# Reordering four pieces of one software-pipelined turn: variance, squares, second norm, last scores

**Trace summary.** The page is one execution under the profiler, slowest core; times in us unless marked ns, Lnnn a source line. Parts: engine busy times, 40 slices in busy tenths (PEclk is TensorE's granted clock), DMA queues, the critical chain, the costliest instruction groups (busy, mean ns, idle before and its releaser), DMA issues.

```text
span 542.1 us, 11823 instructions
## 1 busy us (share of the span) xinstructions
PE 513.6 (95%) x4698; PEld 242.6 (45%) x4698; DVE 420.2 (78%) x711; ACT 370.6 (68%) x663; POOL 143.1 (26%) x156
## 2 busy tenths in 40 slices
PE   5999999999999999999999998989899999999994
PEld 4534455544554554554554543344333333333331
DVE  6438989958968968978978968994478888866674
ACT  1668779769869869869869869865545555455550
POOL 9400111140150150150160161240123132332120
PEclk9999999999999999999999999998999999999998
DMA  3440000000000000000000000000002122121212
GB/s 71 92 101 2 1 23 1 2 23 2 1 23 2 1 23 2 1 24 2 1 2 1 1 2 1 1 2 1 1 2 40 26 34 39 22 40 21 40 21 44
DMA packets 41145, 10.03 MB, mean 19 GB/s; under 512 B 39669, under 2 KB 39837, under 8 KB 41085
## 3 DMA queue, kind: packets, MB, share of 16 engines
q1 hardware_dynamic: 39941, 8.32, 8.5%
q0 software_dynamic: 768, 0.69, 0.6%
q10 hardware_dynamic: 376, 0.21, 0.2%
HBM read 4.62 MB, written 4.59 MB: 17 GB/s over the span
## 4 chain that ended last, share of the span: by engine, by line
PE 58%; DVE 31%; issue 5%; ACT 4%; DMA 1%; ACTq 0%; DVEq 0%
PE QB L1297 10%; PE TB L1041 9%; PE TB L880 8%; PE TB L1049 5%; DVE AT L1440 5%; PE QB L1049 4%; DVE M L1622 3%; PE QB L958 3%; DVE U L1409 3%; PE QB L931 2%; PE TB L958 2%; PE TB L862 2%; PE QB L951 2%; ACT LF_UT L687 2%; DVE V L1681 2%
## 5 line engine op out<-in xcount | busy, mean ns | idle before, releaser
L880 PE MATMUL TB<-U,w2T 64*64 64x512 f32 x896 | 148.4, 599 | 0.5 <-ACT U L564 0.5
L564 ACT ACTIVATE U<-TB 128x512 f32<-128x512 f32 x176 | 96.2, 601 | 33.9 <-PE TB L862 33.5
L804 ACT ACTIVATE E<-TB,bn_t 128x512 f32<-128x512 f32 x106 | 67.1, 684 | 63.3 <-PE TB L1041 63.3
L862 PE MATMUL TB<-X,w_in 42*64 42x512 bf16 x512 | 75.8, 382 | 4.5 <-DMA X<-x_parts_by_row 3.0
L1041 PE MATMUL TB<-XN,fw 64*64 64x512 f32 x512 | 70.7, 599 | 1.5 <-ACT E L572 1.5
L880 PEld LDWEIGHTS TB<-U,w2T 64*64 64x64 f32 x896 | 52.0, 134 | 39.1 <-issue 14.2
L1409 DVE TENSOR_SCALAR U<-TB 128x512 f32<-128x512 f32 x80 | 52.4, 684 | 15.1 <-PE TB L862 15.1
L931 PE MATMUL QB<-XC_IS,wproj 64*64 64x512 f32 x384 | 60.3, 598 | 1.5 <-ACT LI L696 1.0
L1297 PE MATMUL QB<-E,fwo 64*64 64x512 f32 x216 | 56.0, 590 | 0.8 <-DVE E L1753 0.8
L1297 PE MATMUL QB<-E,fwo_sw 64*64 64x512 f32 x216 | 55.2, 590 | 0.0
L497 POOL TENSOR_TENSOR IK<-NN,M 128x512 f32<-128x512 f32 x16 | 20.1, 1275 | 120.2 <-DVE NN L1673 120.2
(11 more groups left out here) (260 smaller groups left out, 960.4 us busy)
## 6 DMA issues: line engine op xcount, KB each, us to landing
result<-V SPq DMA_DIRECT2D x64, 64.0 KB, 1.8
X<-x_parts_by_row SPq DMA_DIRECT2D x45, 48.0 KB
XN<-in_ffn_v SPq DMA_DIRECT2D x2, 256.0 KB, 4.8
XN<-in_ffn_g SPq DMA_DIRECT2D x2, 256.0 KB, 8.2
x_parts_by_row<-XN SPq DMA_DIRECT2D x3, 112.0 KB, 2.8
fw<-in_ffn_W POOLq DMA_DIRECT2D x2, 128.0 KB, 3.8
XN<-in_x SPq DMA_DIRECT2D x1, 224.0 KB, 2.8
X<-x_parts_by_row ACTq DMA_DIRECT2D x3, 48.0 KB
```

Source lines behind the costliest of these rows:

```text
L564: nc.scalar.activation(U3[:, 2 * j:2 * j + 2, 1:T + 1], rowsof(TB[j][:, :]), ACT.Relu)\
L804: nc.scalar.activation(H1[(N_AHEAD + i) % 2][:, k, :], TB[k][:, :], ACT.Relu, bias=bn_t[:, 0, p:p + 1]).then_inc(b["h1"], 1)
L862: mm = pe.matmul(TB[j][half[out_half], :], w_in[D * r:D * r + KA, 0, :], XB[D * r:D * r + KA, buf, 512 * j:512 * j + 512], start=(k == 0), ...
L880: pe.matmul(TB[j][half[r ^ (j in SWAPPED[k, late])], :], w2T[half[r], D * r:D * r + D], U3[half[r], 2 * j:2 * j + 2, 2 * down:2 * down + T ...
```

**Starting point.**

| | before |
|---|---|
| median of 3 runs | 548.57 us (545.21 to 549.11) |
| the profiled execution | 543.99 us, span 542.1 us |
| TensorE busy | 513.6 us, 95% |
| VectorE busy | 420.2 us, 78% |
| ScalarE busy | 370.6 us, 68% |
| GpSimd busy | 143.1 us, 26% |
| one full turn, 233.63 to 274.33 us | 40.70 us: PE 40.22, DVE 34.20, ACT 33.59, POOL 11.32 busy |

**Task.**

```python
# 1. mixer: eight recurrent steps in both directions
for _ in range(8):
    up   = relu(a + shift_r(up)   @ W2.T + b2)
    down = relu(a + shift_l(down) @ W2.T + b2)
h = relu(c + shift_r(up) @ W4.T + b4 + shift_l(down) @ W4.T + b4)
# 2. gated linear attention (mLSTM) on layernorm(h)
q, k, v, gates = projections of layernorm(h)
m' = max(lf + m, li);  i_s = exp(li - m');  f_s = exp(lf + m - m')
M = f_s * M + i_s * outer(v, k);  n = f_s * n + i_s * k
out = sigmoid(o) * (M q) / max(|n.q|, 1e-6)
h = h + out / rms(out) * norm_scale
# 3. eight dense experts on layernorm(h), weighted by a softmax
h = h + sum_e w_e * expert_e(layernorm(h))
```

**Change tried.** The variance of attention's norm, in full turns, is computed inside layer 1 beside the second pair, whose banks 2 and 3 are now both swapped there. ScalarE takes the squares of that norm ahead of the squares of the late group, and interleaves those with the relus. On VectorE the first half of the weighted values moves ahead of the carry, and the second norm's two products move from behind the values to between their halves; ScalarE computes the factor for them inside layer 7's relus. The last scores (6, 7) go ahead of layer 7 on TensorE.

```diff
--- before.py
+++ after.py
@@ -282,7 +282,7 @@
         ahead = {n: sem("ahead_" + n) for n in ("l1_mm", "h1", "l2_mm", "h2")}
 
         SWAPPED = {(k, late): (1, 3) for k in range(1, 8) for late in (False, True)}
-        SWAPPED[3, True] = (1, 2, 3)
+        SWAPPED[1, True] = SWAPPED[3, True] = (1, 2, 3)
         turned = {(j, k, late): sum(j in SWAPPED[i, late] for i in range(1, k)) % 2
                   for j in range(4) for k in range(1, 9) for late in (False, True)}
 
@@ -559,7 +559,7 @@
 
             def relu(it, k, js=range(4)):
 
-                for j in js if k in ON_ACT else (0, 2):
+                for j in js if k in ON_ACT else [j for j in js if j % 2 == 0]:
                     act.wait_ge(s["mix_mm"], 32 * it + 4 * k + j + 1)
                     nc.scalar.activation(U3[:, 2 * j:2 * j + 2, 1:T + 1], rowsof(TB[j][:, :]), ACT.Relu)\
                         .then_inc(s["relu_a"], 1)
@@ -646,7 +646,7 @@
                     act.wait_ge(s["hr_out"], 2 * l + h + 1)
                     nc.scalar.activation(SQL[:, hs(h)], HR[:, hs(h)], ACT.Square).then_inc(s["sqo_out"], 1)
 
-                if late:
+                if late and not full:
                     squares(0)
                     if not last:
                         squares(1)
@@ -661,12 +661,17 @@
                     squares(1)
                 if last_late:
                     ahead_h2(5)
-                if mix:
+                if full:
+                    relu(it, 1, (0,))
+                    squares(0)
+                elif mix:
                     relu(it, 1)
                 if att:
                     if not plain:
                         after(act, s["oe_out"], 2 * a)
                     for h in range(2):
+                        if full and h == 1:
+                            relu(it, 1, (2,))
                         act.wait_ge(s["var_mm"], 2 * a + h + 1)
                         nc.scalar.activation(RS_FS[:, hs(h)], QB[2 + h][:, :], ACT.Ln, bias=TOK_EPS)\
                             .then_inc(s["rs_ln"], 1)
@@ -676,7 +681,11 @@
                             .then_inc(s["rs_out"], 1)
                 if last:
                     ahead_h1(1)
-                if mix:
+                if full:
+                    relu(it, 2, (0,))
+                    squares(1)
+                    relu(it, 2, (2,))
+                elif mix:
                     relu(it, 2)
                 if att and plain:
                     att_plain(a, ga)
@@ -764,7 +773,11 @@
                     ahead_h1(4)
                     ahead_h2(3)
                     ahead_h1(5)
-                if mix:
+                if full:
+                    relu(it, 7, (0, 1))
+                    second_factor()
+                    relu(it, 7, (2, 3))
+                elif mix:
                     relu(it, 7)
                 if it == 1:
                     row_deviations()
@@ -772,8 +785,6 @@
                     for h in range(2):
                         act.wait_ge(s["ut_mm"], 2 * a + h + 1)
                         nc.scalar.activation(LF_UT[:, hs(h)], QB[h][:, :], ACT.Identity).then_inc(s["ut_out"], 1)
-                    if full:
-                        second_factor()
                     act.wait_ge(s["ut0_mm"], a + 1)
                     nc.scalar.activation(UT0[:, :], QB[2][:, :], ACT.Identity).then_inc(s["ut0_out"], 1)
                 if att:
@@ -883,7 +894,13 @@
             def layer(it, k, buf, late, beside=None):
 
                 for p in range(2):
-                    if p == 1 and late and k == 3:
+                    if p == 1 and beside and k == 1:
+                        for h, j in enumerate((2, 3)):
+                            beside(h)
+                            bank_sum(it, k, j, late)
+                            inputs(k, j, buf, late)
+                        continue
+                    if p == 1 and beside:
                         for h, j in enumerate((3, 2)):
                             beside(h)
                             bank_sum(it, k, j, late)
@@ -1095,14 +1112,17 @@
                     pe.wait_ge(s["den_sq"], 2 * G - 1)
                     pe.transpose(QB[0][0:1, 0:P], wide_f[:, 0:1], ident[:, :]).then_inc(range_mm, 1)
                     ahead_step(6)
-                if mix:
-                    layer(it, 1, buf, late)
-                if att:
-                    for h in range(2):
-                        pe.wait_ge(s["sq_out"], 2 * a + h + 1)
-                        if not plain:
-                            after(pe, s["hr_out"], 2 * a + h - 1)
-                        same_half(QB[2 + h], mean_mat, SQ[:, hs(h)], s["var_mm"])
+                def variance(h):
+                    pe.wait_ge(s["sq_out"], 2 * a + h + 1)
+                    if not plain:
+                        after(pe, s["hr_out"], 2 * a + h - 1)
+                    same_half(QB[2 + h], mean_mat, SQ[:, hs(h)], s["var_mm"])
+
+                if mix:
+                    layer(it, 1, buf, late, variance if full else None)
+                if att and not full:
+                    for h in range(2):
+                        variance(h)
                 if last:
                     pe.wait_ge(s["den_sq"], 2 * G - 2)
                     ahead_step(1)
@@ -1120,7 +1140,7 @@
                     same_half(QB[2 + h], mean_mat, SQL[:, hs(h)], s["rms_mm"])
 
                 if mix:
-                    layer(it, 3, buf, late, rms)
+                    layer(it, 3, buf, late, rms if late else None)
                 if late and (plain or not mix):
                     for h in range(2):
                         rms(h)
@@ -1166,6 +1186,7 @@
                         mm.then_inc(s["var2_mm"], 1)
                 if full:
                     second_pair(it, 6, buf, late)
+                    scores(a, (6, 7))
                     first_pair(it, 7, buf, late)
                     project(a, l, 5, late)
                     second_pair(it, 7, buf, late)
@@ -1218,8 +1239,6 @@
                             pe.wait_ge(rec, J * REC + 2)
                             pe.matmul(QB[0][:, :], sel, K[:, hs(h)], start=True, stop=True)
                             pe.matmul(QB[1][:, :], sel, Q[:, hs(h)], start=True, stop=True).then_inc(bcast_mm, 1)
-                if full:
-                    scores(a, (6, 7))
                 if mix:
                     final(it, buf, late, *((turn_values, denominator) if att and not plain else ()))
                 if att and not plain:
@@ -1613,6 +1632,16 @@
                             .then_inc(s["q_out"], 1)
                 if mix:
                     relu(it, 4)
+                def weighted_value(h):
+                    dve.wait_ge(s["proj_mm"], 12 * a + 10 + h + 1)
+                    nc.vector.scalar_tensor_tensor(out=V[:, hs(h)], in0=QB[2 + h][:, :], scalar=col("bv"), in1=SQ[:, hs(h)],
+                                                   op0=ALU.add, op1=ALU.mult).then_inc(s["u_out"], 1)
+
+                def second_norm():
+                    for h in range(2):
+                        dve.wait_ge(s["rs2_out"], 2 * l + h + 1)
+                        nc.vector.tensor_tensor(xn2(gl, h), hh(gl, h), RSL[:, hs(h)], ALU.mult).then_inc(s["xn2_out"], 1)
+
                 def running_max(ns):
                     dve.wait_ge(s["decay0_out"], a + 1)
                     after(dve, s["nq_out"], 2 * a)
@@ -1664,6 +1693,8 @@
                         dve.wait_ge(s["e2_out"], 2 * a + h + 1)
                         dve.wait_ge(s["q_out"], 2 * a + h + 1)
                         nc.vector.tensor_tensor(MR[:, hs(h)], RS_FS[:, hs(h)], Q[:, hs(h)], ALU.mult).then_inc(s["qe_out"], 1)
+                    if full:
+                        weighted_value(0)
                     dve.wait_ge(s["carry_out"], a + 1)
                     dve.wait_ge(s["ik_out"], 2 * a + 2)
                     nc.vector.scalar_tensor_tensor(out=IK4[:, :, 1, 0:1], in0=carry[:, :].unsqueeze(2), scalar=math.exp(-REF),
@@ -1676,10 +1707,11 @@
                     relu(it, 6)
                 if att and not plain:
                     scores(a, range(6, 8))
-                    for h in range(2):
-                        dve.wait_ge(s["proj_mm"], 12 * a + 10 + h + 1)
-                        nc.vector.scalar_tensor_tensor(out=V[:, hs(h)], in0=QB[2 + h][:, :], scalar=col("bv"), in1=SQ[:, hs(h)],
-                                                       op0=ALU.add, op1=ALU.mult).then_inc(s["u_out"], 1)
+                    if full:
+                        second_norm()
+                    else:
+                        weighted_value(0)
+                    weighted_value(1)
                     for n in range(SB):
                         dve.wait_ge(s["u_out"], 2 * a + n // 2 + 1)
                         nc.vector.tensor_scalar(V0[:, C * n:C * n + C], V[:, T * n:T * n + C], lam[:, n:n + 1],
@@ -1688,10 +1720,8 @@
                     fold_columns()
                 if mix:
                     relu(it, 7)
-                if late and gl < G - 1:
```

(5 more changed lines are left out.)

**Outcome.** The edit cost 4.1% of the run time.

| | before | changed |
|---|---|---|
| median | 546.89 us (544.97 to 549.11, 4 runs) | 567.89 us (567.08 to 568.99, 4 runs) |
| ratio | | 1.0406, 95% interval 1.0364 to 1.0447 |
| profiled execution, span | 543.99 us, 542.1 us | 567.08 us, 565.3 us |
| mean granted clock of TensorE | 0.990 | 0.971 |

What follows compares the result with a forecast made beforehand. VectorE's chain to `V_UT` was taken to bound each full turn's end: about 1.8 us more, 0.5 us back, 1.3 us a turn, times six about 8 us, from 548.6 to 556.5 us; predicted 556 us, range 547 to 563.

Steps and rivals of the forecast that it cites:

- The main cause: End of each full turn: VectorE works nearly without a gap up to `V_UT`, so work put ahead of it moves the end.
- the cost of the products: Second norm's two products on VectorE ahead of `V_UT`: about 1.8 us more a turn.
- upper price: Second norm's two products on VectorE: about 2.2 us a turn if the collision with GpSimd's `IK` stays.
- undisturbed estimate: Second norm's two products on VectorE without GpSimd's work beside them: 1.25 us a turn.
- two prices: Second norm's products on VectorE: about 2.2 us a turn with the collision, 1.25 us undisturbed; about 1.8 us taken.
- The sum: Each full turn: about 1.8 us more, 0.5 us back, is 1.3 us; times six about 8 us.
- What could have turned it the other way: Products meet no GpSimd work or hide behind projection 5's wait; front gives 1.15 us plus 0.3 us: 545 us.
- The front: Variance beside layer 1's second pair, norm's squares earlier on ScalarE: projections start some 0.4 to 0.6 us earlier a turn.
- Moving the values and the scores: First half of values and last scores moved: only reorders work, given nothing; value's projection just in time, near 268.9.

**Why the prediction was right in direction and wrong in size.**

The forecast was 556 us, from 1.3 us more in each of the six full turns. Measured were 567.89 us; a turn in which the clock fell was 3.66 us longer, the one in which it did not 2.05 us.

**The main cause, forecast in kind.** VectorE makes `V_UT`, the scaled values, and TensorE waits for them at the end of each turn. The second norm's two products now stand on VectorE ahead of `V_UT`. The forecast had it right that VectorE's chain sets the end of the turn. With this move alone undone the kernel took 548.93 us instead of 567.89; with this move alone made (and the factor it needs) in the kernel before, 564.39 us instead of 545.95.

**The first step that failed: the cost of the products.** The forecast took about 1.8 us, between 1.25 us undisturbed and 2.2 us beside GpSimd's two products of `IK`. They cost 2.66 us. Its upper price had no reason: in the kernel before, the same two products had already taken 2.51 us beside GpSimd's work. When GpSimd was made to start after them they cost 1.2 us, so the undisturbed estimate was good and the collision is real; but then `V_UT` took 2.52 us instead of 0.86, and the kernel 570.85 us. By going halfway between its two prices the forecast allowed for a collision that goes away; in the one run that took it away from these products, it came back at `V_UT`. Under "SBUF: two separate sides" the Trainium skill's page "SBUF — State Buffer" says of the port pair shared by VectorE and GpSimd that for VectorE's operations in a two-port mode or with two inputs from SBUF it is "an **exclusive lock**, not a bandwidth split", which whoever starts first holds for the whole instruction. The traces agree as far as they go: the norm's products, with two inputs from SBUF, took 2.66 us for both beside `IK` and 1.2 us without it, and the value's product, with one input from SBUF and one from PSUM, 0.74 us in either case. Of the four `V_UT` products of a turn, about 0.27 us each when alone, two took 0.91 and 1.30 us when GpSimd's products, about 1.25 us each, ran beside them.

**The step that was missing: the clock.** The sum had no term for what a pause does to TensorE afterwards. A pause of 2.06 us was followed by a granted clock of 0.50 (1.2 instead of 2.4 GHz) from about 290.5 to 293.9 us in a turn looked at closely (worked out from windows of 1 us with 0.74 at the one edge, 0.56 at the other, and 0.50 between). In the traced execution this followed five of the six pauses, and what TensorE and ScalarE do behind the pause took about 1.6 us longer each time. With the pause filled by repeated transposes, and nothing else changed, the clock stayed at 1.00 in all six turns and the kernel took 558.30 us instead of 567.89: 9.6 us, nearly half of the loss. The Trainium skill's page "TensorE: Matmul & The Clock Gate", section "What's actually happening", says that the engine's recent activity sets this clock; the two runs agree. With 2.66 us for the products and the forecast's 0.5 us for the front, the sum without this term would have been 13 us, still 8 us short of the 21 us measured.

The kernel before already shows such a case behind the full turns. Here is TensorE's work with the pause of 2.32 us ahead of it, and a window of 4 us that begins 0.7 us into that work, with a granted clock of 0.57 (third figure from the end):

```profile
366.15 1.68 PE L951 MATMUL QB<-HH,center_mat 64*64 64x512 f32 x6 [2.32 <-DVE HH L1637]
366.83:370.83 4.00, 4.00 (x24) 2.25 (x26) 0.34 (x1) 1.45 (x4) 0.20 (x1) 0.57 0.01 2
```

**What could have turned it the other way.** The forecast named it: the products would meet no GpSimd work, or would hide behind VectorE's wait for the projection of the values. But the products met `IK`, and that wait was only 0.29 us and stands ahead of them.

**The front.** The front is the stretch from the end of `V_UT` to the gate's exponential. From the variance computed beside layer 1 and the squares taken earlier, 0.4 to 0.6 us a turn was forecast; 0.75 us was measured at full clock (13.01 against 13.76 us). Right in kind, a little low; the shares of the two were not separated.

**Moving the values and the scores "only reorders work; I give it nothing".** This was wrong for the first half of the values. Put ahead of the carry it waits 0.29 us for its projection and delays the scan on which `IK` depends, so that `IK` lies over more of `V_UT`, which took 1.69 us instead of 1.04 in the kernel with the norm put back. The wait may come of both moves together, as the last scores, 0.85 us of TensorE, now stand ahead of that projection; no run separates them. Putting the first half of the values back too brought the kernel from 548.93 to 541.87 us (ratio to before from 1.0049 to 0.9954). What was kept then, the front and the last scores ahead of layer 7, is 0.5% faster than before (0.1 to 0.8%). The scores' own share was not separated from the front's.

**The sum as it came out**, from the trace: products +2.66, wait for the projection about +0.38 and `V_UT` shorter by 0.25, as the norm took its collision, in each of six turns, which is 16.7 us; the clock +1.62 behind five of the pauses, 8.1 us; the front -0.75 behind five of the six turns, 3.8 us back (behind the last full turn the variance is not moved). Together 21.1 us in the full turns, against 21.0 us measured between the medians.

**What to carry to other kernels.**

Before work is moved ahead of the last thing that another engine waits for, read what a third engine does in that place: here a collision for SBUF that was removed from one product reappeared in the next one. Price a new pause of TensorE twice, once as its length and once as the slow stretch that may follow; whether the second is there is read from the granted clock just behind the pause. Work that moves earlier on a full engine delays what starts its neighbours, so it need not be free even if the order is all that changes.

**What was not expected of the hardware.**

A pause of TensorE of 2.06 us, and one of 1.7 us, between stretches in which it was busy was followed by 3 us and more at the lower clock level in five of six turns each; why not in the sixth stays open. Pauses of 0.65 us, in the kernel with the norm put back, were not followed by it in any of six turns. In the turns looked at closely the clock did not fall within the pause but after work had begun again: about 0.8 us after in one turn (289.65 to about 290.5 us), about 1.4 us in another (111.61 to about 113.0 us). With 16 useless transposes added to each full turn's TensorE work the kernel was 9.6 us faster.
